# A mixture-of-experts router: ranks counted in PSUM inside the gate phase, places packed with the first tile, a bf16 map of places

### What is the reference?

```python
logits = x @ Wg + bg                       # 6250 x 64
vals, idx = jax.lax.top_k(logits, TOP_K)   # TOP_K = 2
gates = jax.nn.softmax(vals, axis=-1)
e_flat = idx.reshape(-1)
tok = jnp.arange(N * TOP_K) // TOP_K
order = jnp.argsort(e_flat)
counts = jnp.bincount(e_flat, length=E)    # E = 64 experts
offs = jnp.concatenate([jnp.zeros((1,), counts.dtype), jnp.cumsum(counts)[:-1]])
rank = jnp.arange(N * TOP_K) - offs[e_s]   # e_s = e_flat[order]
valid = rank < CAP                         # CAP = 1024
slot = jnp.where(valid, e_s * CAP + rank, E * CAP)
buf = jnp.zeros((E * CAP + 1, D), x.dtype).at[slot].set(x[tok_s])
# two dense layers per expert on buf, then scattered back, weighted with gates
```

### What was edited?

In `route`, GpSimd makes two bf16 matrices (`earlier`, the triangle, and `others`, its complement) and a table `twos` that holds each number twice. VectorE compares the two chosen indices of a tile with that table, which gives `pick` in bf16. TensorE adds `earlier` times `pick` of the tile to one PSUM bank, `state`; ScalarE copies that bank over the tile's logits, as the rank within each expert; then TensorE adds `others` times `pick`, so the bank holds the counts of all tiles so far in every row. The two new steps join the staggered loops, whose leads shift.

In the rank phase the count matmuls, the chain of totals and the second pass over the choices are gone. The first tile of each expert is found with shifts and a scan on VectorE, scaled by 2^14 and added to the ranks, so that one product and one reduction give both; shifts and masks take them apart. The map works on groups of four tiles: VectorE makes bf16 one-hots of lane and tile and the lane times the tile's turn, ScalarE the lane times the row number, and TensorE multiplies twice for each choice, into two banks (row and turn), from which token and place are put together. A function `hold_clock`, which would keep TensorE busy with matmuls, is defined and called nowhere. TensorE has two small matmuls in the rank phase ahead of the map.

```diff
-def route(net, tokens, xm, logits, top, top_i):
+def hold_clock(pe, net, count, width=512):
+    wide = bc(net.ones[:, :], 1, [Q, width // Q, Q])
+    for _ in range(count):
+        pe.matmul(net.bank[7][:, 0:width].rearrange("p (k n) -> p k n", n=Q), net.ones[:, :], wide, start=True, stop=True)
+def route(net, tokens, xm, logits, top, top_i, pick, twos, state):
...
     a = net.a
     RING = 4
+    RANKED = 5
     with net.phase("route") as ph:
...
+        earlier, others = ph.sb("earlier", [P, P], BF16), ph.sb("others", [P, P], BF16)
...
         def before(dve, t):
...
             @block.gpsimd
             def _(pool):
+                pool.tensor_copy(earlier[:, :], net.tri[0:P, 0:P]).then_inc(s_exact, 1)
+                pool.tensor_scalar(others[:, :], net.tri[0:P, 0:P], -1.0, 1.0, ALU.mult, ALU.add).then_inc(s_exact, 1)
+                pool.tensor_copy(twos[:, :, :], bc(net.iota_i[:, :], 2, [Q, MT, 2])).then_inc(s_exact, 1)
                 pool.wait_ge(s_recip, 1)
                 for t in range(1, T, 2):
                     y = node_row(xm, t)
...
                 for n, to in enumerate((net.root_in, net.root_loop)):
                     act.wait_ge(s_clip, n + 1)
                     act.activation(to[:, :], to[:, :], ACT.Sqrt).then_inc(s_root, 1)
-                for t in range(T):
+                def columns(t):
                     act.wait_ge(s_turned, t + 1)
                     if t >= RING:
                         act.wait_ge(s_product, t - RING + 1)
                     act.activation(cols[t % RING][:, :], turned[t % 3][:, 0:2 * P], ACT.Copy).then_inc(s_copied, 1)
+                def ranks(t):
+                    act.wait_ge(s_open, t + 1)
+                    act.activation(logits[:, t, :], state[0:P, 0:X_EXP], ACT.Copy).then_inc(s_ranked, 1)
+                staggered(T, (RANKED, columns), (0, ranks))
             @block.tensor
             def _(pe):
...
                                        start=(c == 0), stop=(c == 1))
                     mm.then_inc(s_product, 1)
+                def add_ones(by, t):
+                    for k in (0, 1):
+                        mm = pe.matmul(state[0:P, 0:X_EXP], by[:, :], pick[:, t, :, k], start=(by is earlier and t + k == 0),
+                                       stop=(k == 1), skip_group_check=True)
+                    return mm
+                def prefix(t):
+                    pe.wait_ge(s_pick, t + 1)
+                    if t:
+                        pe.wait_ge(s_ranked, t)
+                        add_ones(others, t - 1)
+                    add_ones(earlier, t).then_inc(s_open, 1)
                 pe.wait_ge(s_w, 32)
-                staggered(T, (2, turn), (0, choose))
+                pe.wait_ge(s_exact, 3)
+                staggered(T, (RANKED + 1, turn), (RANKED - 1, choose), (0, prefix))
+                pe.wait_ge(s_ranked, T)
+                add_ones(others, T - 1)
             @block.vector
             def _(dve):
...
                 def index(t):
                     dve.wait_ge(s_top, t + 1)
-                    dve.max_index(top_i[:, t, :], top[:, t, :], logits[:, t, :])
+                    dve.max_index(top_i[:, t, :], top[:, t, :], logits[:, t, :]).then_inc(s_index, 1)
+                def choice(t):
+                    dve.wait_ge(s_index, t + 1)
+                    dve.tensor_tensor(pick[:, t, :, :], bc(top_i[:, t, 0:2], 1, [P, X_EXP, 2]), twos[0:P, 0:X_EXP, :],
+                                      ALU.is_equal).then_inc(s_pick, 1)
                 dve.wait_ge(s_w, 32)
-                staggered(T, (8, even), (2, logit), (1, best), (0, index))
+                dve.wait_ge(s_exact, 3)
+                staggered(T, (9, even), (3, logit), (2, best), (1, index), (0, choice))
                 dve.wait_ge(s_root, 2)
                 for to in (net.root_loop, net.mean_in):
                     dve.reciprocal(to[:, :], to[:, :])
...
         free = net.acc[:, T * D:2 * T * D]
         logits = mask
-        route(net, tokens, xm, logits, top, top_i)
+        choosing = ExitStack()
+        pick = choosing.enter_context(nc.sbuf_tensor("moe_pick", [P, T, X_EXP, 2], BF16))
+        twos = choosing.enter_context(nc.sbuf_tensor("moe_twos", [Q, MT, 2], BF16))
+        state = net.bank[6]
+        route(net, tokens, xm, logits, top, top_i, pick, twos, state)
         with net.phase("rank") as ph:
...
+            FIELD = 1 << 14
+            LANE_BITS, FIELD_BITS = 7, 14
...
+            ranks = mask
...
+            picked = free[:, 0:2 * T * X_EXP].rearrange("p (t k e) -> p t k e", k=2, e=X_EXP)
...
+            GROUP, RING = 4, 3
+            groups = [(g, t, min(GROUP, T - t)) for g, t in enumerate(range(0, T, GROUP))]
...
             with ph.block() as block:
                 @block.gpsimd
                 def _(pool):
...
+                    pool.iota(turn_i[:, :, :], [[1, T], [SECOND, 2]], base=0, channel_multiplier=0,
                               allow_small_or_imprecise_dtypes=True).then_inc(s_number, 1)
...
+                    pool.iota(row_number[:, :], [[1, 1]], base=1, channel_multiplier=1,
                               allow_small_or_imprecise_dtypes=True).then_inc(s_number, 1)
+                    pool.iota(spare, [[Q, MT]], base=2 * N + 1, channel_multiplier=1,
+                              allow_small_or_imprecise_dtypes=True).then_inc(s_number, 1)
+                    pool.wait_ge(s_number, 3)
+                    pool.tensor_copy(turn_bf[:, :, :], turn_i[:, :, :]).then_inc(s_number, 1)
                 @block.tensor
                 def _(pe):
...
+                    pe.wait_ge(s_ends, 1)
+                    pe.matmul(small[0:X_EXP, 0:1], ends[0:1, :], net.ones[0:1, 0:1], start=True, stop=True).then_inc(s_end, 1)
                     pe.wait_ge(s_past, 1)
                     pe.matmul(exp_h[0:1, 0:MT], net.ones[0:X_EXP, 0:1], past[:, :], start=True, stop=True).then_inc(s_rows, 1)
...
+                    for g, first, count in groups:
+                        b = g % RING
+                        pe.wait_ge(s_tile, g + 1)
+                        pe.wait_ge(s_turn, g + 1)
+                        pe.wait_ge(s_row, g + 1)
+                        for j in range(count):
+                            for k in (0, 1):
+                                ends_here = dict(start=(first + j + k == 0), stop=(first + j == T - 1 and k == 1))
+                                pe.matmul(by_turn[:, 0:MT], lane_turn[b][:, j, :, k], tile_hot[b][:, j, :, k], **ends_here)
+                                mm = pe.matmul(by_row[:, 0:MT], lane_row[b][:, j, :, k], tile_hot[b][:, j, :, k], **ends_here)
+                        mm.then_inc(s_map, 1)
                 @block.scalar
                 def _(act):
...
                     act.wait_ge(s_diff, 1)
                     act.activation(gate[:, :, 1], diff[:, :], ACT.Exp).then_inc(s_exp, 1)
+                    act.wait_ge(s_number, 4)
+                    for g, _, count in groups:
+                        b = g % RING
+                        act.wait_ge(s_lane, g + 1)
+                        if g >= RING:
+                            act.wait_ge(s_map, g - RING + 1)
+                        act.activation(lane_row[b][:, 0:count, :, :], lane_hot[b][:, 0:count, :, :], ACT.Copy,
+                                       scale=row_number[:, 0:1]).then_inc(s_row, 1)
                 @block.vector
                 def _(dve):
...
+                    step = Chain(dve, s_step)
                     dve.tensor_tensor(diff[:, :], top[:, :, 1], top[:, :, 0], ALU.subtract).then_inc(s_diff, 1)
...
+                    dve.memset(zero[:, :], 0.0)
+                    step(dve.tensor_scalar(count_i[:, :], state[0:P, 0:X_EXP], float(CAP), float(Q - 1), ALU.min, ALU.add))
+                    step(dve.tensor_scalar(tiles_i[:, :], count_i[:, :], LANE_BITS, None, ALU.arith_shift_right))
+                    step(dve.tensor_scalar(tiles[:, :], tiles_i[:, :], float(FIELD), None, ALU.mult))
+                    step(dve.tensor_tensor_scan(ends[:, :], zero[:, :], tiles[:, :], 0.0, ALU.add, ALU.add))
+                    dve.sem_inc(s_ends, 1)
+                    step(dve.tensor_tensor(start[:, :], ends[:, :], tiles[:, :], ALU.subtract))
+                    step(dve.tensor_tensor(ranks[:, :, :], ranks[:, :, :], bc(start[:, :], 1, [P, T, X_EXP]), ALU.add))
+                    step(dve.tensor_tensor(picked, pick[:, :, :, :].rearrange("p t e k -> p t k e"),
+                                           bc(ranks[:, :, :], 2, [P, T, 2, X_EXP]), ALU.mult))
                     dve.wait_ge(s_end, 1)
...
+                    step(dve.tensor_scalar(end_col[:, :], small[0:X_EXP, 0:1], 1.0 / FIELD, None, ALU.mult))
+                    dve.tensor_scalar(past[:, :], net.iota_i[0:X_EXP, 0:MT], end_col[:, :], None, ALU.is_ge).then_inc(s_past, 1)
+                    step(dve.tensor_reduce(both[:, :], picked.rearrange("p t k e -> p (t k) e"), AX_X, ALU.add))
```

(121 more changed lines are left out.)

20 lines of the change are left out of this document (removed).

### What did one profiled run look like?

One profiled execution on the slowest core, in us unless ns is written; L12 is line 12 of the kernel. 1 busy time (PEld: TensorE's weight loads), 2 busy tenths in 40 slices (PEclk: granted clock), 3 DMA queues, 4 the chain that ended last, 5 costly groups with the idle time before them and its releaser, 6 DMA issues. The chain is left out here.

```text
span 5629.2 us, 103953 instructions
## 1 busy us (share of the span) xinstructions
PE 4489.1 (80%) x22392; PEld 3522.4 (63%) x22392; DVE 3716.0 (66%) x11701; ACT 1944.2 (35%) x6091; POOL 3600.5 (64%) x3930
## 2 busy tenths in 40 slices
PE   4667777774899996777778877777665799999998
PEld 3545555553699894555555655444333788888887
DVE  7556666667511118555555556666777799999997
ACT  1322222222122223322222252221000777777775
POOL 0167777773366661577777747777777377777771
PEclk9888999997899998889998988898777899999998
DMA  6255555552599995455555537666554488888885
GB/s 186 63 142 147 151 150 151 150 154 59 185 339 337 333 317 116 133 150 148 150 151 153 151 110 205 198 205 190 162 161 144 125 260 260 258 260 260 260 259 107
DMA packets 688909, 1046.79 MB, mean 186 GB/s; under 512 B 210427, under 2 KB 532825, under 8 KB 687664
## 3 DMA queue, kind: packets, MB, share of 16 engines
q0 software_dynamic: 174048, 461.21, 29.7%
q1 hardware_dynamic: 270449, 411.16, 23.4%
q10 hardware_dynamic: 243904, 168.82, 9.7%
HBM read 809.10 MB, written 237.32 MB: 186 GB/s over the span
## 5 line engine op out<-in xcount | busy, mean ns | idle before, releaser
L856 POOL DMA_INDIRECT agg_msg<-table,src_c x2346 | 2224.7, 948 | 714.2 <-issue 690.1
L964 PE MATMUL bank<-agg_msg,agg_hot 128*125 x4992 | 1670.7, 447 | 731.2 <-SPq L1059 520.3
L964 PEld LDWEIGHTS bank<-agg_msg,agg_hot 128*125 128x125 f32 x4992 | 1004.1, 216 | 1295.9 <-issue 1132.5
L882 DVE TENSOR_TENSOR acc<-acc,bank 125x256 f32 x2496 | 1047.0, 419 | 736.8 <-PE bank L964 713.5
L1941 POOL DMA_INDIRECT tp_src<-table,tp_idx x832 | 806.0, 969 | 296.3 <-issue 251.0
L1955 ACT ACTIVATE tp_hots<-tp_hot,tp_weight 128x125 f32<-128x125 f32 x2496 | 814.1, 390 | 275.6 <-PE bank L1972 237.2
L864 DVE TENSOR_SCALAR agg_hot<-iota_i,dst_p 128x126 f32<-128x126 f32 x2496 | 777.3, 312 | 53.0 <-PEq L1119 29.2
L1972 PEld LDWEIGHTS bank<-tp_msg,tp_hots 128*125 128x125 f32 x4992 | 680.3, 189 | 47.7
L1972 PE MATMUL bank<-tp_msg,tp_hots 128*125 128x128 f32 x4992 | 685.1, 274 | 0.0
L992 ACT ACTIVATE agg_made<-bank,agg_made 128x128 f32<-128x128 f32 x786 | 288.6, 367 | 875.3 <-PE bank L944 836.0
L1968 PE MATMUL bank<-tp_msg,tp_hot 128*125 128x256 f32 x1664 | 559.1, 418 | 27.0 <-DVE tp_msg L1993 25.9
(11 more groups left out here) (368 smaller groups left out, 5376.4 us busy)
## 6 DMA issues: line engine op xcount, KB each, us to landing
tp_weight<-edge_rows SPq DMA_DIRECT2D x832, 130.0 KB
edge_rows<-agg_made ACTq DMA_DIRECT2D x262, 390.0 KB, 3.5
acc<-in_L_w_laid_dram SPq DMA_DIRECT2D x162, 512.0 KB
acc<-in_L_gnn_w_dram SPq DMA_DIRECT2D x162, 512.0 KB
kept_hots<-acc ACTq DMA_DIRECT2D x208, 252.0 KB
tp_hot<-kept_hots SPq DMA_DIRECT2D x208, 252.0 KB, 4.1
agg_msg<-table,src_c POOLq DMA_INDIRECT x2346, 2.9
table<-tab_out SPq DMA_DIRECT2D x40, 560.0 KB
```

The source lines that it names most:

```text
L856: pool.indirect_dma_start(out=msg[:, c % RING_C, 0:D], out_offset=None, in_=table[:, :], in_offset=bass.IndirectOffsetOnAxis(ap=net.src_c[ ...
L882: dve.tensor_tensor(row, row, bank[0:P, 0:D], ALU.add).then_inc(s_add, 1)
L964: pe.matmul(net.bank[w % BANKS][0:P, 0:sums], hot[w % HOTS][:, 0:P], node_row(msg, slots[w]), start=True, stop=True).then_inc(s_sum, 1)
```

### How long did it take before?

| what | us |
|---|---|
| median of three runs | 5664.42 |
| fastest and slowest of the three | 5652.27, 5665.23 |
| time of the profiled execution | 5630.82 |
| its span | 5629.2 |
| VectorE busy in the span | 3716.0 |
| TensorE matmul busy in the span | 4489.1 |

### Did it help?

New time over old: 0.9871, so faster.

| | before | after |
|---|---|---|
| median, us | 5659.61 (4 runs) | 5591.18 (4 runs) |
| range, us | 5652.27 to 5665.23 | 5566.91 to 5595.70 |
| profiled execution, us | 5630.82 | 5590.51 |

The ratio is 0.9871, with a 95% interval of 0.9839 to 0.9903. A second set of runs gave 5585.69 us against 5642.37 us, 0.9893 (0.9875 to 0.9911). The medians differ by 68 and 57 us, the profiled executions by 40 us: the experiments say why.

What follows compares the result with a forecast made beforehand. VectorE alone was taken to set the pace between the gate phase and the first expert load, so its savings should come off the end: 60 + 16 - 9 = 67 us less, about 5598 us, between 5575 and 5625 us.

Steps and rivals of the forecast that it cites:

- Ahead of the map: 60 us less: Rank phase before the map: VectorE's 82.1 us falls to 22 us, three passes at 17.1 us plus some twenty small steps.
- The map and its tail: 16 us less: End of the rank phase: the map falls from 46 us to 30 us, between 22 and 45; tail stays near 4 us.
- The reserve for a TensorE that starts the map at 0.50: Map: taken at 30 us, not 22, partly because TensorE starts it at clock 0.50 with two products a choice.
- The gate phase: 9 us more: Gate phase: one more VectorE step, about 0.2 us a tile, passes GpSimd and adds about 7 us; last tile's counts add 2.
- The strongest case against: Gate phase: VectorE-TensorE-ScalarE-TensorE chain serialises tiles at 2.5 us, adding 78 us; about 5682 us; slower by over 0.3% given 0.03.

### Why was the prediction right, and what in it was not?

The forecast was 5598 us, 67 us less; the medians fell by 68 us (5659.61 to 5591.18), and by 57 us in a second set of runs. The main cause is shown by the trace: the phase that ranks the choices, in which VectorE sets the pace and no other phase runs, fell from 132.2 to 49.4 us. The gate phase in front of it gave back more than forecast, since TensorE runs it at 0.50 of its clock and is full there. That the sum still met the first set to 1 us is luck: one term was too small and another too large.

1. *Ahead of the map: 60 us less.* Priced as one pass over 3200 values and two over 6400 at 1.07 ns each, plus twenty short steps. Measured: 82.1 us before, 21.2 us after, 60.9 us less, with the passes at 3.49, 6.82 and 6.80 us. Right, and the largest term.

2. *The map and its tail: 16 us less.* The map was put at 30 us between bounds of 22 and 45, because no row priced bf16. It took 24.4 us, 1.95 us for a group of four tiles without a gap on VectorE, and the tail 3.8 us, so 22 us less. Between 1024 values at 0.69 us and 1296 at 0.83 us a further bf16 value costs 0.51 ns, half the f32 price. The Trainium skill, "VectorE: DVE Perf Modes", section "Mode 2×_1P — pack two bf16 into one 32-bit read", says that two neighbouring 16-bit values go through a step at once if they lie side by side; the trace agrees in the 0.51 ns, and with the two choices of a token laid apart the first step took 4.67 us and not 0.69. That is also far above the 1.1 us of the f32 price, so more was lost than the pairing; what, stays open. The reserve for a TensorE that starts the map at 0.50 was not needed: with ten wide matmuls ahead of the map, which bring its clock to 0.96 there, the rank phase kept its 49.4 us.

3. *The gate phase: 9 us more.* This is the step that failed. It said that one more step of 0.2 us a tile would lift VectorE past GpSimd, so that VectorE sets the pace and the phase grows by 7 us, and that the last tile's counts add 2; the four products that TensorE gets more in each tile had no price of their own. In the trace after the change VectorE has 14.43 us of work in 20 and TensorE 20.00, at a clock of 0.50. The phase took 88.0 us and not the 62 that 53.1 and 9 make. With four wide matmuls in front of it the same instructions ran at 1.00 and took 58.5 us, and the kernel took 5563.50 us. There VectorE (9.78 of 10 us), TensorE (9.76) and GpSimd (9.58) are all nearly full, so that VectorE alone sets the pace is not shown there either.

4. *What the 9 us were counted from.* The profile before has the gate phase at a clock of 1.00. A second profile of the same kernel has it at 0.50, with TensorE full and 64.6 us in place of 53.1. So there are two prices: at 0.50 the change costs the phase 23.4 us (64.6 to 88.0), of which 21.5 are TensorE's, 0.43 us for each of 50 tiles (1.15 us before, 1.58 after); at 1.00, with the wide matmuls in both kernels, 5 us (53.1 to 58.3). The forecast was near the second; every profile of the changed kernel without wide matmuls ahead of the gate phase shows the first. At 0.50 on both sides the sum is 23.4 - 83 = 60 us less, which lies between the two measured differences. The two profiled executions differ by only 40 us. The one before had the clock in the gate phase and the one after did not, which takes 11.5 us off and leaves 48; 5.5 us more went back in the expert phase that follows (648.8 to 654.3 us), whose length varied from 647 to 656 us over all profiles for a reason that stays open; the last 2 us lie elsewhere.

5. *Why the sum came out.* The map was 6 us better than forecast and the gate phase 14 us worse with both kernels at 0.50; so the two errors offset each other in part, and the rest, 8 us, is less than the 11 us by which the two sets of runs differ. The strongest case against, a chain that serialises the tiles at 2.5 us each, did not come: a tile took 1.58 us. Waits in the chain from VectorE through TensorE and ScalarE were not what bounded it: TensorE had no gap (20.00 of 20 us), and with the counts moved eight tiles back, which gives VectorE's choice that much more time, the phase was no shorter (91.7 us).

6. *Why the clock is at 0.50.* It is not the counts: in the kernel before with only the new VectorE step added, and in the changed kernel with the counts moved eight tiles back, TensorE was full with the f32 gate matmuls and stayed at 0.50. Nor does the mixture lose the clock: at 1.00 it stayed there to the end of the tiles. What makes the clock rise in one execution of the kernel before and not in another, with the same matmuls in the same order, no run here shows.

### What carries over to other kernels?

A phase of small matmuls on a TensorE that has just been idle can have two prices, and one profile shows one of them; look at the granted clock of the stretch in more than one profile before a cost is read from it, and put a few wide matmuls into the wait in front of it (here four, 6 us long, worth 22 us of median to the changed kernel, and only 6 us, hardly clear of noise, to the kernel before). Work moved off a serial VectorE phase into a pipelined one paid here, but the engine that takes it must have room at its low clock, not only at its high one. With bf16 on VectorE lay out what is written so that neighbours in the walk are neighbours in memory.

### What did the runs show of the hardware?

A TensorE that the profile calls full does not have to get its clock. In the gate phase of the changed kernel it had 20.00 us of work in each 20 us window from 1300 to 1360 us and stayed at 0.50; four matmuls of 512 columns brought 1.00 by the window that begins at 1290 us, and it then stayed with the matmuls that had not raised it. The Trainium skill, "TensorE: Matmul & The Clock Gate", section "Part 1: The HAM clock gate (the "warmup" mystery)", says that the low clock is the default and that activity releases it. The runs agree that an idle TensorE falls to 0.50 (with the wide matmuls, from 0.99 in the last window of the gate phase to 0.50 in the next 10 us, with 1.58 us of work) and that the wide matmuls release it; that sustained work always does, they do not bear out.

VectorE's choice step of 128 values took anything from 0.27 to 0.75 us while GpSimd worked and 0.27 or 0.28 us each time when GpSimd was done. In the changed kernel all eight that took 0.52 us or more began while a TENSOR_TENSOR of GpSimd was running and ended about 0.15 us after it. One of them, GpSimd's instruction ahead of it, and one without GpSimd, by the timelines of VectorE and GpSimd:

```profile
1325.63 0.72 POOL L1440 TENSOR_TENSOR acc<-acc 125x256 f32<-125x256 f32 x1
...
1325.82 0.69 DVE L1527 TENSOR_TENSOR moe_pick<-moe_top_i,moe_twos 125x128 bf16<-125x128 uint32 x1
...
1362.26 0.27 DVE L1527 TENSOR_TENSOR moe_pick<-moe_top_i,moe_twos 125x128 bf16<-125x128 uint32 x1
```

And bf16 results written apart cost VectorE 4.67 us for 1024 values, almost seven times the 0.69 us of the same values side by side, in the first step of the map.
